# Layer 3 of an adjacency and expert kernel: activations as the stationary operand in place of weights, output by nodes

## Chip, cores and metric

One core of a Trainium2 chip. The time is device microseconds of one execution, as the median of several. Engines: PE (TensorE, with its weight loads as PEld), DVE (VectorE), ACT (ScalarE), POOL (GpSimd) and SP (SyncE, which here issues nearly all DMAs).

## What is computed

128 batches of 128 nodes with 256 features pass a gated graph layer and then a mixture of 8 experts of three linear layers each, all in f32.

```
x = x + gnn(layernorm(x), adj, ...)               # gives x1
n2 = layernorm(x)
w  = softmax(mean(n2, over batches) @ Wr + br)    # per node, 8 experts
h  = relu(bn1(einsum('bfd,edh->bfeh', n2, W1) + b1))
h  = relu(bn2(einsum('bfeh,ehk->bfek', h, W2) + b2))
y  = einsum('bfeh,ehd->bfed', h, Wo) + bo         # layer 3
x  = x + einsum('bfed,fe->bfd', y, w)
```

The softmax needs the mean over all batches, so layer 3's sum over experts can only begin when every batch has passed layer normalisation. f32 products come from the PE's faster type fp32r: each operand is split into a rounded high part and a low rest, and hi x hi, low weights x high activations and high weights x low activations are summed.

## The kernel before

Four batches form a block: R = 512 columns (4 batches x 128 nodes), NQ = 32 blocks. KC = 2 halves of 128 features. A unit is one expert of one block; there are NU = 256.

**First part** (`slot`, lines 1052 to 1080 on PE): for each block the graph layer, and for each unit layer 1 and layer 2. Activations lie by features: partitions are features, columns are nodes. `layer` (line 974) issues, for each half h of the output features and each half c of the input, matmuls with a 128x128 piece of weights as the stationary operand and 512 columns of activations as the moving one: high weights (L980), low weights (L982), and high weights with the activations' low part (L988). Twelve matmuls of 512 columns make a layer of a unit. The relu'd result of layer 2, z2, goes to DRAM, 512 KB per unit, and so does x1 (512 KB per block). ACT does the relu (L496), DVE splits (L798, L800). Near the end of this part, in the slot with s = NQ, come the mean (`feat`, L1018), the softmax, the spread of its weights (L1037) and `mix_bo` (L1045), which mixes bo by them.

**Second part, layer 3** (`out_tiles`, `tile`): for each block d and expert e, SP loads z2 into a ring of four (`load_z2`), DVE multiplies it by the expert's weight (`weigh`, L855), ACT copies the high part (`h2_hi`, L586), DVE subtracts for the low part (`split_lo`, L863), and PE runs `layer3`: twelve matmuls of 512 columns with Wo's pieces as stationary operand. All eight experts add up in two banks of PSUM (2 par and 2 par + 1, par being d's parity), which ACT has seeded with the mixed bo (`seed_bo`, L630). `start=False` everywhere makes the matmuls add to that seed. The sum comes out by features, whereas the output must be by nodes: ACT copies it to yT (`copy_yT`, L639), PE turns it with eight 128x128 transposes (`y_transposes`, L1107) into banks 4 to 7, and DVE adds x1 (`output`, L904), in the tile of x1 itself, which SP then stores. These steps of block d - 1 lie in block d: copy_yT behind h2_hi of e = 0, the transposes behind layer3 of e = 1, output behind split_lo of e = 4, the store at e = 6.

Each engine's order is what its own program writes; semaphores join them. h2h and h2l have two buffers each: h2_hi(n) and split_lo(n) wait for layer3(n - 2). PE waits for h2h at the start of a unit and for h2l behind its first four matmuls.

Of the kernel before, what the change touches and what calls it, by code (L numbers as in the profile page):

```python
# [11 lines left out]
P = 128  # L12
# [4 lines left out]
def adj_ffn_kernel(  # L17
# [49 lines left out]
    with ExitStack() as ctx:  # L67
# [15 lines left out]
        w_hi = sb("w_hi", [P, NL, E * WCOLS], F32R)  # L83
        w_lo = sb("w_lo", [P, NL, E * WCOLS], F32R)
# [14 lines left out]
        bo_mixT = sb("bo_mixT", [P, KC, N])  # L99
# [58 lines left out]
        yT = sb("yT", [P, KC, Q, N])  # L158
# [58 lines left out]
        s_bomix = sem("bo_mixT_psum_ready")  # L217
        s_bc = sem("w_broadcast_psum_ready")
        s_wb = [sem(f"w_broadcast_ready{i}") for i in range(2)]
        s_bo = sem("bo_mixT_ready")  # L220
        s_boseed = sem("bo_mixT_seeded")
# [6 lines left out]
        s_yT = sem("yT_ready")  # L228
        s_y = sem("y_transposed")
        s_x1in = [sem(f"x1_loaded{i}") for i in range(2)]  # L230
        s_out = sem("out_ready")
        s_outst = [sem(f"out_stored{i}") for i in range(2)]
# [66 lines left out]
        def _(sp):  # L299
# [27 lines left out]

            sp.dma_start(adj_sb[:], adj).then_inc(s_adj_in, 16)
# [19 lines left out]
            def slot(s, par):  # L348
                u0 = (s - 1) * E
                for u in range(E):  # L350
# [11 lines left out]
                    if u == 4 and at(s, NQ):  # L362

                        sp.wait_ge(s_x1st, NQ * 16)
                        sp.wait_ge(s_acc, NQ + 1)
                        sp.wait_ge(s_xT, NQ * KC)
                        sp.wait_ge(s_zst[0], NQ * 16)
                        sp.wait_ge(s_zst[1], NQ * 16)
                        for n in range(ZRING):
                            load_z2(n, n)  # L370

# [4 lines left out]
            def load_x1(t, par):  # L376

                if some(t - 2):
                    sp.wait_ge(s_outst[par], half_count(t - 2, par))
                sp.dma_start(x1_in[par][:].rearrange("p q d -> p (q d)"),  # L380
                             x1_dram[bass.ds(t, 1), :, :].rearrange("a n c -> n (a c)")).then_inc(s_x1in[par], 16)

            def store(t, par):
# [3 lines left out]
                             x1_in[par][:]).then_inc(s_outst[par], 16)  # L387

            def tile(d, par):
                for e in range(E):  # L390
# [7 lines left out]
                    if e == 1:  # L398
                        load_x1(d, par)
                    if e == 6 and some(d - 1):  # L400
                        store(d - 1, 1 - par)
# [5 lines left out]
                         x1_in[1][:, 0:2, :]).then_inc(s_outst[1], 16)  # L407
            sp.wait_ge(s_last, 16)
            sp.wait_ge(s_outst[0], NQ // 2 * 16)
            sp.wait_ge(s_outst[1], NQ // 2 * 16)  # L410
# [60 lines left out]
        def _(act):  # L471
# [156 lines left out]
            def seed_bo(par):  # L628

                nc.scalar.activation(bank[:, 2 * par:2 * par + 2, :].rearrange("p k (q n) -> p k q n", n=N),  # L630
                                     bo_mixT[:, :, None, :].to_broadcast([P, KC, Q, N]),
                                     ACT.Copy).then_inc(s_boseed, 1)
# [10 lines left out]
            relu2(NU - 2, E - 2)  # L643
            act.wait_ge(s_bo, 1)
            act.wait_ge(s_z1, NU * KC)
            seed_bo(0)
            relu2(NU - 1, E - 1)

            def tile(d, par):
                for e in range(E):  # L650
                    if some(d - 1) or e > 0:
                        h2_hi(d * E + e, e)
                    if e == 0 and some(d - 1):
                        copy_yT(d - 1, 1 - par)
                    if e == 1 and some(d + 1, NQ):
                        if some(d - 1):
                            act.wait_ge(s_yT, d)
                        else:
                            act.wait_ge(s_z2, NU * KC)
                        seed_bo(1 - par)  # L660
# [3 lines left out]
            act.wait_ge(s_y, NQ - 1)  # L664
            for c in range(KC):
                act.wait_ge(s_l3, NU + c)
                nc.scalar.activation(yT[:, c].rearrange("p q n -> p (q n)"), bank[:, 2 + c, :],
                                     ACT.Copy).then_inc(s_yT, 1)
            act.wait_ge(s_out, NQ + 1)
            act.dma_start(out[(NQ - 1) * Q + 2:NQ * Q, :, :].rearrange("b n d -> n b d"),  # L670
                          x1_in[1][:, 2:4, :]).then_inc(s_last, 16)
# [3 lines left out]
        def _(dve):  # L675
# [190 lines left out]
            def softmax(u):  # L866
# [32 lines left out]
            def output(d, par):  # L899

                dve.wait_ge(s_y, d + 1)
                dve.wait_ge(s_x1in[par], half_count(d, par))
                rows = x1_in[par][:].rearrange("p q d -> p (q d)")
                nc.vector.tensor_tensor(rows, bank[:, 4 + 2 * par:6 + 2 * par, :].rearrange("p k c -> p (k c)"), rows,  # L904
                                        ALU.add).then_inc(s_out, 1)

            def tile(d, par):
                for e in range(E):
# [5 lines left out]
                    if e == 4 and some(d - 1):  # L914
# [4 lines left out]
            dve.wait_ge(s_x1in[1], half_count(NQ - 1, 1))  # L919
            for half in range(2):  # L920
                dve.wait_ge(s_y, NQ + half)
                rows = x1_in[1][:, 2 * half:2 * half + 2, :].rearrange("p q d -> p (q d)")
# [232 lines left out]
```

## Times and profile before

| | us |
|---|---|
| median of 3 runs | 2273.96 (2272.52 to 2274.71) |
| the profiled execution | 2273.56 |
| its span | 2271.8 |
| PE busy | 2240.7 (99%) |
| weight loads busy | 1857.9 (82%) |
| DVE busy | 1632.7 (72%) |
| ACT busy | 1383.2 (61%) |
| granted TensorE clock, mean | 0.993 |

Busy is the time in which an engine has at least one instruction under way. PE's matmuls are pipelined: a record is longer than the distance to the next start, and the end of it is modelled. A weight load (PEld) of one matmul runs beside the matmul ahead of it. The time of a plain f32 matmul is that of two instructions in the records.

### The profile page before, as it was taken

Reading aid. Unit: us, or ns where it says so; the run is one execution under the profiler, and the core shown is the slowest. Engines: PE = TensorE matmul, PEld = TensorE weight load, DVE = VectorE, ACT = ScalarE, POOL = GpSimd, SP = SyncE. Lnnn points to the kernel's source line nnn. Section 1 sums busy time; section 2 is a strip of 40 time slices with the busy share of each in tenths; the row PEclk is TensorE's granted clock in tenths of the full one; section 3 lists DMA queues with packets and bytes.
Section 4 is the critical chain, followed back from the end, with each engine's and each line's share of the span. In section 5 each row is a group of like instructions: output and inputs, shape, how many; then the busy total and the mean of one; then the engine's idle time right before and its main releaser. Section 6 shows DMA issues by size and latency. Waiting matters only on the chain.

```text
span 2271.8 us, 33098 instructions
## 1 busy us (share of the span) xinstructions
PE 2240.7 (99%) x10206; PEld 1857.9 (82%) x10206; DVE 1632.7 (72%) x2891; ACT 1383.2 (61%) x2015; POOL 126.3 (6%) x268
## 2 busy tenths in 40 slices
PE   5999999999999999999999999999999999999999
PEld 4888888888888888888888888878888888888887
DVE  7766666666666666666666666548888888888887
ACT  4767667676676766776677767665444444444443
POOL 2100001000010001000010000000000000000000
PEclk7999999999999999999999999999999999999999
DMA  3332222232233223232232322336676767676765
GB/s 117 125 116 112 111 110 114 108 120 111 102 120 117 114 102 120 111 120 103 109 120 107 114 111 116 125 140 217 227 239 223 240 222 241 221 241 221 240 221 194
DMA packets 125360, 343.08 MB, mean 151 GB/s; under 512 B 11498, under 2 KB 51602, under 8 KB 125330
## 3 DMA queue, kind: packets, MB, share of 16 engines
q1 hardware_dynamic: 123762, 341.78, 42.5%
q10 hardware_dynamic: 1568, 0.92, 0.1%
q8 instruction: 16, 0.26, 0.0%
q14 instruction: 14, 0.11, 0.0%
HBM read 174.88 MB, written 167.77 MB: 151 GB/s over the span
## 4 chain that ended last, share of the span: by engine, by line
PE 98%; DVE 0%; ACT 0%; issue 0%; DVEq 0%
PE bank L980 31%; PE bank L982 31%; PE bank L988 31%; PE bank L972 2%; PE bank L954 1%; PE bank L1107 1%; PE bank L964 1%; DVE h1l L800 0%; ACT x_buf L540 0%; PE bank L1018 0%; PE bank L1037 0%; DVE h1h L798 0%; DVE w_lo L709 0%; ACT h2h L586 0%; PE bank L1045 0%
## 5 line engine op out<-in xcount | busy, mean ns | idle before, releaser
L496 ACT ACTIVATE z<-bank,bn_shift,bn_scale 128x512 f32<-128x512 f32 x1024 | 785.6, 777 | 459.2 <-PE bank L988 456.1
L798 DVE CAST h1h<-z 128x1024 fp32r<-128x1024 f32 x256 | 177.4, 693 | 511.8 <-PE bank L988 508.4
L586 ACT ACTIVATE h2h<-z2d 128x1024 fp32r<-128x1024 f32 x256 | 271.0, 1058 | 343.6 <-PE bank L988 338.4
L980 PE MATMUL bank<-h1h,w_hi 128*128 128x512 f32 x1024 | 410.9, 401 | 0.4 <-ACT z L496 0.4
L980 PE MATMUL bank<-h2h,w_hi 128*128 128x512 f32 x1024 | 401.2, 392 | 0.0
L980 PE MATMUL bank<-xh,w_hi 128*128 128x512 f32 x1024 | 399.6, 390 | 0.7 <-ACT xh L520 0.7
L982 PE MATMUL bank<-h1h,w_lo 128*128 128x512 f32 x1024 | 399.3, 390 | 0.0
L982 PE MATMUL bank<-xh,w_lo 128*128 128x512 f32 x1024 | 399.3, 390 | 0.0
L982 PE MATMUL bank<-h2h,w_lo 128*128 128x512 f32 x1024 | 398.7, 389 | 0.0
L863 DVE TENSOR_TENSOR h2l<-z2d,h2h 128x1024 fp32r<-128x1024 f32 x256 | 313.0, 1223 | 92.5 <-ACT h2h L586 88.7
L800 DVE TENSOR_TENSOR h1l<-z,h1h 128x1024 fp32r<-128x1024 f32 x256 | 313.9, 1226 | 8.7
L988 PE MATMUL bank<-xl,w_hi 128*128 128x512 f32 x1024 | 316.5, 390 | 0.0
L988 PE MATMUL bank<-h2l,w_hi 128*128 128x512 f32 x1024 | 315.6, 389 | 0.0
L988 PE MATMUL bank<-h1l,w_hi 128*128 128x512 f32 x1024 | 315.3, 389 | 0.0
L855 DVE TENSOR_TENSOR z2d<-z2d,w_bcast 128x1024 f32<-128x1024 f32 x256 | 311.8, 1218 | 2.3 <-DMA z2d<-z_scratch 2.0
L980 PEld LDWEIGHTS bank<-xh,w_hi 128*128 128x128 f32 x1024 | 192.7, 188 | 41.1 <-ACT xh L520 1.1
L988 PEld LDWEIGHTS bank<-h1l,w_hi 128*128 128x128 f32 x1024 | 192.2, 188 | 41.0
L988 PEld LDWEIGHTS bank<-xl,w_hi 128*128 128x128 f32 x1024 | 192.8, 188 | 40.2
L982 PEld LDWEIGHTS bank<-xh,w_lo 128*128 128x128 f32 x1024 | 192.8, 188 | 40.0
L988 PEld LDWEIGHTS bank<-h2l,w_hi 128*128 128x128 f32 x1024 | 191.1, 188 | 41.3
L982 PEld LDWEIGHTS bank<-h2h,w_lo 128*128 128x128 f32 x1024 | 192.3, 188 | 39.0
L980 PEld LDWEIGHTS bank<-h2h,w_hi 128*128 128x128 f32 x1024 | 192.3, 188 | 39.0
(96 smaller groups left out, 1806.7 us busy)
## 6 DMA issues: line engine op xcount, KB each, us to landing
z_scratch<-z SPq DMA_DIRECT2D x256, 512.0 KB, 2.6
z2d<-z_scratch SPq DMA_DIRECT2D x256, 512.0 KB, 4.0
x_ring<-in_x_dram SPq DMA_DIRECT2D x32, 512.0 KB, 4.2
x_scratch<-x_ring SPq DMA_DIRECT2D x32, 512.0 KB, 3.4
x_in<-x_scratch SPq DMA_DIRECT2D x32, 512.0 KB, 4.9
out_dram<-x_in SPq DMA_DIRECT2D x31, 512.0 KB, 4.8
w_raw<-in_L_ffn_W_dram SPq DMA_DIRECT2D x16, 256.0 KB, 2.8
w_raw<-in_L_ffn_Wo_dram SPq DMA_DIRECT2D x8, 256.0 KB, 3.1
```

What stands on the lines that cost most here:

```text
L496: return nc.scalar.activation(z, bank[:, b, :], ACT.Relu, bias=bn_shift[:, layer, i:i + 1], scale=bn_scale[:, layer, i:i + 1])
L586: nc.scalar.activation(h2h[:, e % 2, :], z2d[:, e % ZRING, :], ACT.Copy).then_inc(s_h2h, 1)
L798: nc.vector.tensor_copy(h1h[:, par], z1[:, par]).then_inc(s_h1h, 1)
L800: nc.vector.tensor_tensor(h1l[:, par], z1[:, par], h1h[:, par].bitcast(F32), ALU.subtract).then_inc(s_h1l, 1)
L855: nc.vector.tensor_tensor(z, z, w_bcast[:, e:e + 1, :].to_broadcast([P, KC * Q, N]), ALU.mult).then_inc(s_zw, 1)
L863: nc.vector.tensor_tensor(h2l[:, e % 2, :], z2d[:, e % ZRING, :], h2h[:, e % 2, :].bitcast(F32), ALU.subtract).then_inc(s_h2l, 1)
L954: ins = nc.tensor.transpose(bank[:, 7 - c, q * N:(q + 1) * N], x2_buf[:, q, c * P:(c + 1) * P], ident[:])
L964: ins = nc.tensor.transpose(bank[:, 6, q * P:(q + 1) * P], mix[:, q * P:(q + 1) * P], ident[:])
L972: ins = nc.tensor.matmul(out_ps[:, q], mixT[:, q * P:(q + 1) * P], h_ring[:, par, q, :], start=False, stop=True, skip_group_check=True)
L980: nc.tensor.matmul(dst, w_at(w_hi, n, e, c, h), hi[:, rows], start=(not seeded and c == 0), stop=False, skip_group_check=seeded)
L982: nc.tensor.matmul(dst, w_at(w_lo, n, e, c, h), hi[:, rows], start=False, stop=False, skip_group_check=seeded)
L988: ins = nc.tensor.matmul(dst, w_at(w_hi, n, e, c, h), lo[:, rows], start=False, stop=(last and c == KC - 1), skip_group_check=seeded)
```

## The change

Layer 3 turns its operands round. The stationary operand is now a 128x128 piece of h2 (128 features x the 128 nodes of one batch), and the rows of Wo stream past it, so that the result has nodes as partitions and the 256 output features as columns. The high and low weights lie in one tensor `w_parts`, and one matmul streams both, 2 x 256 columns, into the two halves of a bank: columns 0 to 255 collect the products with high weights, 256 to 511 those with low weights. The product with h2's low part takes the high weights alone, 256 columns. Each batch of the block has a bank of its own, so a block takes four banks, and two blocks all eight.

The seeds are now x1 (first half of each bank) and the mixed bo (second half), written by ACT for block d + 1 behind h2_hi of e = 3. At the end of a block ACT copies the second halves to x_out (`copy_half`) and DVE adds the first halves (`output`, now behind split_lo of e = 1). SP stores x_out at e = 4 and loads x1 one block earlier. No transposes, no yT. bo is mixed directly by nodes in one matmul, DVE copies it one step earlier (u = 6), and `write_banks` issues two matmuls into banks 6 and 7 so that all of their columns have been written by PE before they are seeded.

```diff
-        w_hi = sb("w_hi", [P, NL, E * WCOLS], F32R)
-        w_lo = sb("w_lo", [P, NL, E * WCOLS], F32R)
+        w_parts = sb("w_parts", [P, 2, NL, E * WCOLS], F32R)
+        w_hi, w_lo = w_parts[:, 0], w_parts[:, 1]
...
-                    if e == 1:
-                        load_x1(d, par)
-                    if e == 6 and some(d - 1):
-                        store(d - 1, 1 - par)
+                    if e == 1 and some(d - 1) and some(d + 1, NQ):
+                        sp.wait_ge(s_seed, d)
+                        load_x1(d + 1, 1 - par)
+                    if e == 4 and some(d - 1):
+                        store(d - 1)
...
-            def copy_yT(d, par):
-
+            def seed(d, par):
+
+                first = 4 * (1 - par)
+                act.wait_ge(s_x1in[par], half_count(d, par))
+                if some(d - 2):
+                    act.wait_ge(s_out, d - 1)
+                nc.scalar.activation(bank[:, first:first + 4, 0:D], x1_in[par][:], ACT.Copy)
+                nc.scalar.activation(bank[:, first:first + 4, D:2 * D], bo_mix[:, None, :].to_broadcast([P, Q, D]),
+                                     ACT.Copy).then_inc(s_seed, 1)
...
+            def copy_half(d, par):
+
+                first = 4 * (1 - par)
                 act.wait_ge(s_l3, d * E + E)
                 if some(d - 1):
-                    act.wait_ge(s_y, d)
-                nc.scalar.activation(yT[:].rearrange("p c q n -> p (c q n)"),
-                                     bank[:, 2 * par:2 * par + 2, :].rearrange("p k c -> p (k c)"),
-                                     ACT.Copy).then_inc(s_yT, 1)
...
+                    act.wait_ge(s_outst, d * 16)
+                nc.scalar.activation(x_out[:], bank[:, first:first + 4, D:2 * D], ACT.Copy).then_inc(s_half, 1)
...
-                if u == 7:
+                if u == 6:
                     dve.wait_ge(s_bomix, 1)
-                    nc.vector.tensor_copy(bo_mixT[:].rearrange("p c n -> p (c n)"),
-                                          bank[:, 6, 0:KC * N]).then_inc(s_bo, 1)
+                    nc.vector.tensor_copy(bo_mix[:], bank[:, 6, 0:D]).then_inc(s_bo, 1)
...
+                dve.wait_ge(s_half, d + 1)
+                nc.vector.tensor_tensor(x_out[:], bank[:, first:first + 4, 0:D], x_out[:], ALU.add).then_inc(s_out, 1)
...
-                    if e == 4 and some(d - 1):
+                    if e == 1 and some(d - 1):
                         output(d - 1, 1 - par)
...
+            def write_banks():
+
+                pe.wait_ge(s_bo, 1)
+                pe.wait_ge(s_whi, 1)
+                for b in (6, 7):
+                    ins = nc.tensor.matmul(bank[:, b, :], w_at(w_hi, 0, 0, 0, 0), w_hi[:, 0, 0:R], start=True, stop=True)
+                ins.then_inc(s_fresh, 1)
...
+                first = 4 * (1 - par)
                 pe.wait_ge(s_h2h, n + 1)
                 if e == 0:
-                    pe.wait_ge(s_boseed, d + 1)
+                    pe.wait_ge(s_seed, d + 1)
                 if e == 0 and at(d, 0):
                     pe.wait_ge(s_wlo, NW + E)
-                for h in range(KC):
-                    ins = layer(2, e, h, bank[:, 2 * par + h, :], h2h[:, e % 2], h2l[:, e % 2], s_h2l, n + 1,
-                                seeded=True, last=(e == E - 1))
-                    if h == KC - 1 or (at(d, NQ - 1) and e == E - 1):
-                        ins.then_inc(s_l3, 1)
...
                 for q in range(Q):
                     for c in range(KC):
-                        o = (q % 2) * D + c * P
-                        ins = nc.tensor.transpose(bank[:, 4 + 2 * par + q // 2, o:o + P], yT[:, c, q, :], ident[:])
-                ins.then_inc(s_y, 1)
+                        cols = slice(c * R + q * N, c * R + q * N + N)
+                        o = (e * KC + c) * D
+                        nc.tensor.matmul(bank[:, first + q, :].rearrange("p (k d) -> p k d", d=D),
+                                         h2h[:, e % 2, cols], w_parts[:, :, 2, o:o + D], start=False, stop=False,
+                                         skip_group_check=True)
+                pe.wait_ge(s_h2l, n + 1)
+                for q in range(Q):
+                    for c in range(KC):
+                        cols = slice(c * R + q * N, c * R + q * N + N)
+                        o = (e * KC + c) * D
+                        ins = nc.tensor.matmul(bank[:, first + q, 0:D], h2l[:, e % 2, cols], w_hi[:, 2, o:o + D],
+                                               start=False, stop=(e == E - 1 and c == KC - 1), skip_group_check=True)
+                ins.then_inc(s_l3, 1)
```

Where the order moves. PE, from unit e = 1 of block 1 to the next unit, before; `ident,yT` are the transposes of block 0:

```order
L980 MATMUL bank<-h2h,w_hi 128x512 [waits h2_hi_ready]
L982 MATMUL bank<-h2h,w_lo 128x512
L980 MATMUL bank<-h2h,w_hi 128x512
L982 MATMUL bank<-h2h,w_lo 128x512
L988 MATMUL bank<-h2l,w_hi 128x512 [waits h2_lo_ready]
...
L1107 MATMUL bank<-ident,yT 128x128 [waits w_broadcast_ready0,w_broadcast_ready1,bo_mixT_ready,yT_ready]
L1107 MATMUL bank<-ident,yT 128x128 x7
L980 MATMUL bank<-h2h,w_hi 128x512 [waits h2_hi_ready]
```

The same place now, with the last unit of one block and the first of the next:

```order
L1097 MATMUL bank<-w_parts,h2h 128x512 [waits h2_hi_ready]
L1097 MATMUL bank<-w_parts,h2h 128x512 x7
L1105 MATMUL bank<-w_parts,h2l 128x256 [waits h2_lo_ready]
L1105 MATMUL bank<-w_parts,h2l 128x256 x7
L1097 MATMUL bank<-w_parts,h2h 128x512 [waits output_banks_seeded,h2_hi_ready]
L1097 MATMUL bank<-w_parts,h2h 128x512 x7
```

A unit has 16 matmuls instead of 12, the wait for h2l lies behind eight of them instead of four, and the transposes are gone. ACT, from h2_hi of e = 0 of block 30 on, before:

```order
L586 ACTIVATE h2h<-z2d 128x1024 [waits layer3_summed,z2_weighted]
L639 ACTIVATE yT<-bank 128x1024 [waits y_transposed,layer3_summed]
L586 ACTIVATE h2h<-z2d 128x1024 [waits layer3_summed,z2_weighted]
L630 ACTIVATE bank<-bo_mixT 128x1024 [waits yT_ready]
L586 ACTIVATE h2h<-z2d 128x1024 [waits layer3_summed,z2_weighted] x7
```

and now:

```order
L585 ACTIVATE h2h<-z2d 128x1024 [waits layer3_summed,z2_weighted]
L649 ACTIVATE x_out<-bank 128x1024 [waits out_stored,layer3_summed]
L585 ACTIVATE h2h<-z2d 128x1024 [waits layer3_summed,z2_weighted] x3
L633 ACTIVATE bank<-x_in 128x4x256 [waits out_ready,x1_loaded1]
L634 ACTIVATE bank<-bo_mix 128x4x256
L585 ACTIVATE h2h<-z2d 128x1024 [waits layer3_summed,z2_weighted] x5
```

The copy keeps its place, and the seed, now of two instructions, moves two units back and waits for x1's load and DVE's output instead of the copy.

## Rows read from the trace of the kernel before

**Rows 1.** The page: busy time, and the longest chain by line.

```profile
PE 2240.7 (99%) x10206; PEld 1857.9 (82%) x10206; DVE 1632.7 (72%) x2891; ACT 1383.2 (61%) x2015; POOL 126.3 (6%) x268
...
PE 98%; DVE 0%; ACT 0%; issue 0%; DVEq 0%
```

**Rows 2.** Busy us by stretch: length, engines, granted clock, DMA share, GB/s.

```profile
44.00:45.00 1.00, 1.00 (x3) 0.79 (x3) 0.96 (x4) 0.89 (x4) 0.00 (x0) 0.50 0.00 0
...
1500.00:2200.00 700.00, 698.50 (x3192) 577.86 (x3191) 595.37 (x524) 325.51 (x331) 0.00 (x0) 1.00 0.69 228
```

**Rows 3.** Groups, 1545 to 2255 us: count, busy us, mean ns, idle before.

```profile
L980 PE MATMUL bank<-h2h,w_hi 128*128 128x512 f32 x1003 | 393.0, 392 | 0.0
...
L863 DVE TENSOR_TENSOR h2l<-z2d,h2h 128x1024 fp32r<-128x1024 f32 x251 | 306.9, 1223 | 89.8 <-ACT h2h L586 85.9
L855 DVE TENSOR_TENSOR z2d<-z2d,w_bcast 128x1024 f32<-128x1024 f32 x251 | 305.8, 1218 | 2.3 <-DMA z2d<-z_scratch 2.0
L586 ACT ACTIVATE h2h<-z2d 128x1024 fp32r<-128x1024 f32 x251 | 265.7, 1058 | 338.7 <-PE bank L988 333.4 <-DVE z2d L855 5.1
...
L904 DVE TENSOR_TENSOR x_in<-bank,x_in 128x1024 f32<-128x1024 f32 x30 | 36.5, 1218 | 0.0
...
L639 ACT ACTIVATE yT<-bank 128x1024 f32<-128x1024 f32 x31 | 31.9, 1029 | 51.1 <-PE bank L988 51.1
L630 ACT ACTIVATE bank<-bo_mixT 128x1024 f32<-128x1024 f32 x30 | 30.6, 1021 | 0.0
```

**Rows 4.** The chain in order of time: start, us, engine, line, count.

```profile
1033.12 1.73 PE bank L972 x8
...
1491.00 1.78 PE bank L1018 x16
...
1591.81 0.87 PE bank L1107 x8
1614.48 0.87 PE bank L1107 x8
```

**Rows 5.** PE's timeline around one block's transposes: start us, length us.

```profile
1795.68 1.03 PE L1107 MATMUL bank<-ident,yT 128*128 128x128 f32 x8
1796.47 0.48 PE L980 MATMUL bank<-h2h,w_hi 128*128 128x512 f32 x1
1796.78 0.40 PE L982 MATMUL bank<-h2h,w_lo 128*128 128x512 f32 x1
```

**Rows 6.** Timeline of the weight loads: warm-up, logits, behind the transposes.

```profile
6.70 5.33 PEld L936 LDWEIGHTS bank<-ident 128*128 128x128 f32 x47 [0.32 <-issue]
...
1501.60 0.52 PEld L1030 LDWEIGHTS bank<-wr_sb,featT 128*128 128x128 f32 x4
...
1796.44 0.19 PEld L980 LDWEIGHTS bank<-h2h,w_hi 128*128 128x128 f32 x1
1796.55 0.19 PEld L982 LDWEIGHTS bank<-h2h,w_lo 128*128 128x128 f32 x1
```

**Rows 7.** PE's timeline at the lower clock, first matmuls of layer 1.

```profile
44.65 0.63 PE L980 MATMUL bank<-xh,w_hi 128*128 128x512 f32 x1
45.07 0.63 PE L982 MATMUL bank<-xh,w_lo 128*128 128x512 f32 x1
```

**Rows 8.** Timeline where layer 3 begins.

```profile
1532.38 0.69 DVE L709 TENSOR_TENSOR w_lo<-w_raw,w_hi 128x512 fp32r<-128x512 f32 x1
...
1532.96 0.39 PE L980 MATMUL bank<-h1h,w_hi 128*128 128x512 f32 x1
...
1539.35 1.03 ACT L630 ACTIVATE bank<-bo_mixT 128x1024 f32<-128x1024 f32 x1
...
1541.76 0.39 PE L980 MATMUL bank<-h2h,w_hi 128*128 128x512 f32 x1
```

**Rows 9.** Timeline of the tail.

```profile
2265.85 0.62 PE L988 MATMUL bank<-h2l,w_hi 128*128 128x512 f32 x2
...
2266.51 0.60 ACT L667 ACTIVATE yT<-bank 128x512 f32<-128x512 f32 x1 [0.71 <-PE bank L988]
...
2269.03 0.42 ACTq L670 DMA_DIRECT2D out_dram<-x_in  x1
```

More of the change, by code:

```diff
@@ L374, in _, with store @@
             spill(NU - 1, 1)
[L376 to L383, printed above, removed]
+            def store(t):
                 sp.wait_ge(s_out, t + 1)
                 sp.dma_start(out[bass.ds(t * Q, Q), :, :].rearrange("b n d -> n b d"),
-                             x1_in[par][:]).then_inc(s_outst[par], 16)
+                             x_out[:]).then_inc(s_outst, 16)
             def tile(d, par):
@@ L653, in tile @@
                     if e == 0 and some(d - 1):
[L654 to L658, printed above, removed]
+                        copy_half(d - 1, 1 - par)
+                    if e == 3 and some(d + 1, NQ):
+                        if at(d, 0):
+                            act.wait_ge(s_z1, NU * KC)
                             act.wait_ge(s_z2, NU * KC)
-                        seed_bo(1 - par)
+                        seed(d + 1, 1 - par)
             out_tiles(act, tile)
[L664 to L668, printed above, removed]
+            act.wait_ge(s_l3, NU)
+            act.wait_ge(s_outst, (NQ - 1) * 16)
+            for half in range(2):
+                nc.scalar.activation(x_out[:, 2 * half:2 * half + 2, :], bank[:, 2 * half:2 * half + 2, D:2 * D],
+                                     ACT.Copy).then_inc(s_half, 1)
             act.wait_ge(s_out, NQ + 1)
             act.dma_start(out[(NQ - 1) * Q + 2:NQ * Q, :, :].rearrange("b n d -> n b d"),
-                          x1_in[1][:, 2:4, :]).then_inc(s_last, 16)
+                          x_out[:, 2:4, :]).then_inc(s_last, 16)
         @block.vector
@@ L974, in messages, with layer @@
                 ins.then_inc(s_msg, 1)
-            def layer(n, e, h, dst, hi, lo, lo_sem, lo_count, seeded=False, last=True):
+            def layer(n, e, h, dst, hi, lo, lo_sem, lo_count):
                 for c in range(KC):
                     rows = slice(c * R, (c + 1) * R)
-                    nc.tensor.matmul(dst, w_at(w_hi, n, e, c, h), hi[:, rows], start=(not seeded and c == 0),
-                                     stop=False, skip_group_check=seeded)
-                    nc.tensor.matmul(dst, w_at(w_lo, n, e, c, h), hi[:, rows], start=False, stop=False,
-                                     skip_group_check=seeded)
+                    nc.tensor.matmul(dst, w_at(w_hi, n, e, c, h), hi[:, rows], start=(c == 0),
+                                     stop=False)
+                    nc.tensor.matmul(dst, w_at(w_lo, n, e, c, h), hi[:, rows], start=False, stop=False)
                 if h == 0:
@@ L1043, in mix_bo @@
                 pe.wait_ge(s_soft, 6)
-                for c in range(KC):
-                    ins = nc.tensor.matmul(bank[:, 6, c * N:(c + 1) * N], bo_sb[:, c * P:(c + 1) * P], wT[:],
-                                           start=True, stop=True)
-                ins.then_inc(s_bomix, 1)
+                nc.tensor.matmul(bank[:, 6, 0:D], wT[:], bo_sb[:], start=True, stop=True).then_inc(s_bomix, 1)
+            def write_banks():
[4 more added lines that the diff above has]
+                ins.then_inc(s_fresh, 1)
             def slot(s, par):
```

75 lines of the change are left out of this document (27 added, 48 removed).

## Prediction

> **What bounds the kernel now.** I read the page first. PE is busy 99% of the span and the chain of work that ended last is PE's for 98% [rows 1]. PE's busy time counts pipelined matmuls whose ends are modelled, so it alone would prove little. The busy time by stretch says the same for layer 3 in particular: from 1500 to 2200 us PE was without work for 1.5 us of 700, at a granted clock of 1.00, while DVE had 595 us and ACT 326 us of work [rows 2]. So in layer 3 (1541.8 us to the end) a nanosecond on a matmul is a nanosecond on the span, and DVE and ACT have room. The groups of layer 3 [rows 3] give the work of one unit (one expert of one block of four batches, 256 in all): twelve matmuls of 512 columns, one h2_hi on ACT, one weigh and one split_lo on DVE. Once per block come eight transposes on PE, two copies on ACT and one add on DVE.
>
> PE's real pace is not the 390 ns of its records but the distance between starts. The chain in order of time shows the eight transposes of two blocks in succession 22.67 us apart (1591.81 and 1614.48), each time for 0.87 us [rows 4]. 21.80 us are left for 96 matmuls: 227.1 ns each. A unit is 12 x 227.1 = 2725 ns.
>
> **Part 1: the transposes go.** Eight per block for 0.87 us [rows 4]. The timeline agrees: from the first transpose to the second matmul behind them are 1.10 us, 0.227 of it for the matmul between [rows 5]. 31 blocks: -27.0 us. The last block's transposes lie in the tail (part 4). No wait is late in their place: they waited for nothing.
>
> **Part 2: the matmuls of layer 3.** Per unit twelve matmuls of 512 columns become eight of 512 (stationary h2h, moving high and low weights) and eight of 256 (stationary h2l, moving high weights). The columns streamed are the same, 6144. Four loads of the stationary operand and four matmuls more are issued. So everything hangs on p, what one fp32r matmul of 256 columns with a load of its own costs. The trace of before has none. The nearest rows:
> - The load. A load's record is 188 ns, yet 47 loads of the warm-up take 5.33 us: (5.33 - 0.19) / 46 = 112 ns from start to start. Four loads of matmuls with only 8 columns are (0.52 - 0.19) / 3 = 110 ns apart. Two loads for fp32r matmuls behind the transposes start at 1796.44 and 1796.55, 110 ns apart too [rows 6]. Feat's 16 plain f32 matmuls of 128 columns take 1.78 us on the chain, 111 ns each [rows 4]. So about 111 ns is the floor for p, and the rest of the 188 ns overlaps the next load.
> - The stream. While the granted clock was 0.50 (1.2 GHz) [rows 2], 512 columns took from 44.65 to 45.07 us [rows 7], within rounding the 427 ns of 512 / 1.2 with nothing on top. At 2.4 GHz the stream is 213.3 ns and the measured 227.1 has 13.8 ns on top. If this is a price per matmul, p = 106.7 + 13.8 = 120.5. If it is a slower rate per column, p = 113.5.
> - Plain f32 messages: eight matmul instructions in 1.73 us, 216 ns each [rows 4], only 3 ns over 512 cycles. Feat, with half that time of streaming, is 4 to 5 ns over. There the excess did not halve with the stream, so I take the price per matmul, 120.5, and keep 111 and 113.5 as the lower end. The upper end is the messages' 216 ns (they too have 256 columns) or the full 227.1.
>
> Sum: 256 x (8 x 227.1 + 8 x 120.5 - 12 x 227.1) ns = 256 x 55.6 ns = +14.2 us. At 113.5 it is 0, at 111 it is -5.2 us. The moving operand of the eight long ones comes in two runs of 256, 48 KB apart in each partition, into one bank in a row. I cost this at nothing, since weights and activations were read at the same pace.
>
> On the floor: the rows give 111 ns from load to load. The Trainium skill ("TensorE: Matmul & The Clock Gate", LDWEIGHTS) has columns / 1.2 for a load, 107 ns for 128, as long as the 256 columns stream; a rule that speaks against short matmuls with loads of their own. The trace agrees within 4 ns. Its back-to-back gap (N / 2.4 + 2.5 ns, an estimate from that page) would make 512 columns 215.8 and 256 columns 109.2 ns, and part 2 would be +2.7 us. The measured 227.1 contradicts that for this operand type, so the rows decide.
>
> **Part 3: waits, ACT, DVE, SP in the blocks.** ACT gains one instruction of 1024 elements per block: copy_half takes the place of copy_yT and two seeds that of seed_bo. A copy from PSUM is 1.03 us, a seed into it 1.02 [rows 3]. ACT has 326 us of work in 700 [rows 2], so 32 x 1.02 us is covered by its idle time before h2_hi. What stands behind: at e = 0, copy_half starts when PE ends the block, some 0.25 us into the new one, ends at 1.3, and h2_hi of the next unit at 2.3 us, where PE needs it at 2.8. The seeds stand behind h2_hi(e = 3), which runs while PE is in unit e = 2 and ends 1.3 us into it. They end at 3.3 us and h2_hi(e = 4) at 4.3 us, where PE needs it at 5.5. PE waits for h2l only after eight long matmuls, at 1.8 us of a unit, where before it was after four, at 0.9. DVE keeps 17 instructions per block (16 at 1.22 us, output at 1.22 [rows 3]): 20.8 us in a block of 22.2, and less in fact since neighbours overlap (595 us recorded where the sum is over 630). Output moves from e = 4 to e = 1, where split_lo(e = 2) ends at 7.0 to 7.2 us and is due at 7.4. That is the tightest place. It costs nothing if it holds, and up to 0.3 us per block (10 us) if not. SP stores at e = 4 when output is done (about 4.8 us; SP comes there after 9), and load_x1 waits for a seed made in the block before: z2's loads are not held up, and the bytes are the same.
>
> **Part 4: the ends.** write_banks issues two matmuls of 512 columns (0.45 us) behind layer 1 of the last unit, at 1532.96 us, and waits for bo_mix. That copy now stands behind DVE's w_lo, which starts at 1532.38 and takes 0.69 us [rows 8], so it ends near 1533.45: 0.5 us of wait. Together +0.95 us. The first block needs two seeds, not one, ahead of layer 3. ACT was free for them at 1539.35 [rows 8]; they end at 1541.3, layer 3 starts at 1541.76, so nothing. In the tail, the last matmul starts at 2265.85 + 0.62 - 0.39 = 2266.08 and ACT's store is issued at 2269.03 [rows 9]; between lie a copy, four transposes and two adds. Now it is two copies of 0.60 us and an add of 0.65: -0.5 us.
>
> **The sum.** -27.0 + 14.2 + 0.95 - 0.5 = -12.4 us, against the profiled execution's own 2273.56 us (its span is 2271.8; the median shown is 2273.96, 0.4 us more): 2261.2 us.
>
> **Rivals.**
> - A. As above, p = 120.5: 2261 us. Chance 0.47.
> - B. The excess is per column, or only the load's floor counts: p = 113.5 gives 2247, p = 111 gives 2242. For it: the price is nowhere seen to be fixed for fp32r. Chance 0.23.
> - C. The change of length costs: behind feat's or the transposes' short matmuls the next 512-column one took 310 ns and not 227 (1796.47 to 1796.78 [rows 5]). I have put these 84 ns into the 111 ns of the short ones. If they come on top once per unit, 256 x 84 ns = +21.5 us: 2283 us, slower than before. Between this and A lies p = 126.5, where gain and loss cancel (26.6 us / 256 + 908.4 = 8p). Chance 0.10.
> - D. The loads take their recorded 188 ns each without overlap when matmuls are short. In this mechanism 16 loads a unit are 3008 ns, longer than 2725. Averaged over the unit: 256 x 283 ns - 26.6 = +45.9, 2319 us. If the long ones can't lend their slack, p = 188 and 2399 us. Against it: the starts 110 ns apart in [rows 6]. Chance 0.07. The Trainium skill ("Perfetto Trace Analysis", Identifying the Most-Contended Engine) reads TensorE's headroom from the busy share of loads, 82% before [rows 1], which is this result.
> - E. A 256-column matmul is no faster than the messages' 216 ns or than 227: 2457 to 2480 us. The messages' rows speak for it, but there each matmul is two instructions of plain f32, which stream longer per column. Chance 0.04.
> - F. The waits of part 3 decide after all, some 10 us: 2271 us, no change. Chance 0.05. For the rest, 0.04, A's gain is cut to 5 us or so.
>
> **How the numbers follow.** A measurement of this kernel tells 0.2% (4.5 us) from no change. Faster by more: A, B and the rest, 0.74. Within: F, 0.05. Slower by more: C, D, E, 0.21. The likeliest is A: 2261 us. The range goes from B's lower end, 2242, to C with a little on top, 2285. D and E are left out, and a part of C.
>
> **What would show it.** In the profile after: no transposes of yT; in layer 3 starts of the long matmuls 227 ns apart, of the short ones 120 (A), 113 (B), 188 or more (D, E), and a unit of 2.78 us (A), 2.72 (B), 2.86 (C), over 3.0 (D). The load group of the short ones should keep its 188 ns with starts 110 to 120 ns apart. PE's idle time should name neither h2h nor h2l nor the seeds. One wait of 0.5 us for DVE's bo_mix at write_banks. The forecast fails if the group of short matmuls has a pace of over 126 ns, or if long ones change their own pace with h2 as the stationary operand or with a moving operand in two runs.

## The result, and the profile after

| | before | after |
|---|---|---|
| median | 2273.82 us (2272.52 to 2274.71, 5 runs) | 2264.44 us (2263.88 to 2265.25, 5 runs) |
| profiled execution, its span | 2273.56, 2271.8 us | 2264.49, 2262.7 us |

The ratio is 0.9959 with a 95% interval of 0.9945 to 0.9974: 9.4 us faster. The forecast was 12.4 us faster, 2261.2 us, with a range of 2242 to 2285.

The page of the kernel after, busy time and longest chain, as [rows 1]:

```profile
PE 2231.3 (99%) x10974; PEld 1885.9 (83%) x10974; DVE 1631.4 (72%) x2891; ACT 1413.5 (62%) x2047; POOL 126.4 (6%) x268
...
PE 97%; DVE 0%; ACT 0%; issue 0%; DVEq 0%
```

PE is still the bound. It has 768 matmul records more and 9.4 us less of busy time, and ACT has 30 us more of work. By stretch, as [rows 2]:

```profile
1560.00:2200.00 640.00, 640.00 (x3667) 563.21 (x3666) 563.62 (x488) 321.62 (x317) 0.00 (x0) 1.00 0.72 234
```

In these 640 us of layer 3 PE is never idle. Groups of layer 3, as [rows 3], 1545 to 2250 us:

```profile
L1097 PE MATMUL bank<-w_parts,h2h 128*128 128x512 f32 x2019 | 505.7, 392 | 0.0
...
L864 DVE TENSOR_TENSOR h2l<-z2d,h2h 128x1024 fp32r<-128x1024 f32 x253 | 309.3, 1223 | 80.3 <-ACT h2h L585 80.1
...
L1105 PE MATMUL bank<-w_parts,h2l 128*128 128x256 f32 x2022 | 282.0, 282 | 0.0
L1105 PEld LDWEIGHTS bank<-w_parts,h2l 128*128 128x128 f32 x2020 | 275.6, 190 | 19.6
L585 ACT ACTIVATE h2h<-z2d 128x1024 fp32r<-128x1024 f32 x253 | 268.0, 1059 | 298.1 <-PE bank L1105 249.6 <-DVE z2d L856 48.5
...
L634 ACT ACTIVATE bank<-bo_mix 128x1024 f32<-128x1024 f32 x31 | 31.3, 1008 | 0.0
L633 ACT ACTIVATE bank<-x_in 128x1024 f32<-128x1024 f32 x31 | 31.2, 1008 | 0.0
```

The long matmuls keep a record of 392 ns, the short ones have one of 282 ns, and a load is 190 ns as before. What counts are the starts. PE's timeline of the kernel after, where layer 3 begins and in the middle of it, which stands for [rows 5] and [rows 8]:

```profile
1542.74 1.98 PE L1097 MATMUL bank<-w_parts,h2h 128*128 128x512 f32 x8
1544.55 1.11 PE L1105 MATMUL bank<-w_parts,h2l 128*128 128x256 f32 x8
1545.50 2.00 PE L1097 MATMUL bank<-w_parts,h2h 128*128 128x512 f32 x8
...
1701.93 2.00 PE L1097 MATMUL bank<-w_parts,h2h 128*128 128x512 f32 x8
1703.77 1.12 PE L1105 MATMUL bank<-w_parts,h2l 128*128 128x256 f32 x8
1704.72 2.00 PE L1097 MATMUL bank<-w_parts,h2h 128*128 128x512 f32 x8
...
1710.31 2.00 PE L1097 MATMUL bank<-w_parts,h2h 128*128 128x512 f32 x8
```

A unit in the middle takes (1710.31 - 1701.93) / 3 = 2.793 us, 1.84 for the long part and 0.95 for the short one. The first unit, with no short ones ahead of it, takes 2.76 us: 1.81 and 0.95. The loads of that stretch:

```profile
1703.55 1.13 PEld L1105 LDWEIGHTS bank<-w_parts,h2l 128*128 128x128 f32 x8
```

The first two loads are a long matmul apart (0.23 us), so the others are (1.13 - 0.19 - 0.23) / 6 = 118 ns apart, with records of 190 ns that overlap.

### The profile page after: what moved, and what is told of

Its sections match the earlier page's. It is cut to its first block, busy times and chain, and to the rows that moved or that the text cites. A ratio compares the mean times of both kernels' runs of the same rounds, so it can differ in the third digit from the quotient of the medians.

```text
span 2262.7 us, 34647 instructions
## 1 busy us (share of the span) xinstructions
PE 2231.3 (99%) x10974; PEld 1885.9 (83%) x10974; DVE 1631.4 (72%) x2891; ACT 1413.5 (62%) x2047; POOL 126.4 (6%) x268
## 4 chain that ended last, share of the span: by engine, by line
PE 97%; DVE 0%; ACT 0%; issue 0%; DVEq 0%
PE bank L1097 21%; PE bank L977 20%; PE bank L979 20%; PE bank L984 20%; PE bank L1105 11%; PE bank L969 2%; PE bank L951 1%; PE bank L961 1%; DVE h1l L801 0%; DVE h1h L799 0%; ACT x_buf L539 0%; DVE w_parts L710 0%; PE bank L1014 0%; PE bank L1033 0%; ACT h2h L585 0%
## 5 line engine op out<-in xcount | busy, mean ns | idle before, releaser
L1097 PE MATMUL bank<-w_parts,h2h 128*128 128x512 f32 x2048 | 512.8, 392 | 0.0
L1097 PEld LDWEIGHTS bank<-w_parts,h2h 128*128 128x128 f32 x2048 | 368.4, 189 | 65.9
L977 PE MATMUL bank<-h1h,w_parts 128*128 128x512 f32 x1024 | 411.0, 401 | 0.4 <-ACT z L495 0.4
L977 PE MATMUL bank<-xh,w_parts 128*128 128x512 f32 x1024 | 399.6, 390 | 0.7 <-ACT xh L519 0.7
L979 PE MATMUL bank<-h1h,w_parts 128*128 128x512 f32 x1024 | 399.4, 390 | 0.0
L979 PE MATMUL bank<-xh,w_parts 128*128 128x512 f32 x1024 | 399.1, 390 | 0.0
L984 PE MATMUL bank<-xl,w_parts 128*128 128x512 f32 x1024 | 316.0, 390 | 0.0
L984 PE MATMUL bank<-h1l,w_parts 128*128 128x512 f32 x1024 | 315.3, 389 | 0.0
L1105 PEld LDWEIGHTS bank<-w_parts,h2l 128*128 128x128 f32 x2048 | 279.4, 190 | 19.9
L1105 PE MATMUL bank<-w_parts,h2l 128*128 128x256 f32 x2048 | 285.6, 282 | 0.0
L977 PEld LDWEIGHTS bank<-xh,w_parts 128*128 128x128 f32 x1024 | 192.8, 188 | 41.0 <-ACT xh L519 1.1
L984 PEld LDWEIGHTS bank<-h1l,w_parts 128*128 128x128 f32 x1024 | 192.2, 188 | 41.1
L979 PEld LDWEIGHTS bank<-xh,w_parts 128*128 128x128 f32 x1024 | 192.8, 188 | 39.9
L984 PEld LDWEIGHTS bank<-xl,w_parts 128*128 128x128 f32 x1024 | 192.5, 188 | 40.0
L977 PEld LDWEIGHTS bank<-h1h,w_parts 128*128 128x128 f32 x1024 | 192.4, 188 | 39.0 <-issue 1.4
L979 PEld LDWEIGHTS bank<-h1h,w_parts 128*128 128x128 f32 x1024 | 192.6, 188 | 37.8
```

Source lines behind the costliest of these rows:

```text
L977: nc.tensor.matmul(dst, w_at(w_hi, n, e, c, h), hi[:, rows], start=(c == 0), stop=False)
L979: nc.tensor.matmul(dst, w_at(w_lo, n, e, c, h), hi[:, rows], start=False, stop=False)
L984: ins = nc.tensor.matmul(dst, w_at(w_hi, n, e, c, h), lo[:, rows], start=False, stop=(c == KC - 1))
L1097: nc.tensor.matmul(bank[:, first + q, :].rearrange("p (k d) -> p k d", d=D), h2h[:, e % 2, cols], w_parts[:, :, 2, o:o + D], start=False, ...
L1105: ins = nc.tensor.matmul(bank[:, first + q, 0:D], h2l[:, e % 2, cols], w_hi[:, 2, o:o + D], start=False, stop=(e == E - 1 and c == KC - 1) ...
```

## Experiments

All times below are to be compared with 2264.4 us (kernel after) or 2273.8 us (before). Runs without an interval are one profiled execution each. Three prices come out of them, and I give them here so that the runs read more easily: L = 226.6 ns for a long matmul among long ones, S = 120.0 ns for one of 256 columns, and a **turn**, what a unit takes beyond these prices each time that long ones follow short ones.

**1. Two runs or one.** The high and the low weights of each piece side by side:

```diff
-        w_parts = sb("w_parts", [P, 2, NL, E * WCOLS], F32R)
+        w_parts = sb("w_parts", [P, NL, E * KC, 2, D], F32R)
-                                         h2h[:, e % 2, cols], w_parts[:, :, 2, o:o + D], ...
+                                         h2h[:, e % 2, cols], w_parts[:, 2, e * KC + c].rearrange("p k d -> p (k d)"), ...
```

> The changed kernel with the high and low weights of a piece lying side by side (512 columns in one run), nothing else. In its profile a unit of layer 3 takes 2.793 us where 2.781 was forecast: the eight long matmuls take 1.84 us (230 ns each, not 227), the eight short ones 0.95 us (119 ns, not 120.5). But the very first unit of layer 3 has long ones at 226.6 ns. Theory H (handover): a long matmul behind short ones starts late, about 27 ns per unit, and the two runs cost nothing: long part still 1.84 us, 2264.4 us as the changed kernel. Theory T (two runs): each long matmul pays 3.5 ns for the jump between the runs: long part 1.81 us, 256 x 0.028 = -7 us, 2257 us.

2264.45 us (5 runs; ratio to before 0.9961, 0.9947 to 0.9975). Timeline of this kernel:

```profile
1701.32 2.00 PE L1096 MATMUL bank<-w_parts,h2h 128*128 128x512 f32 x8
1703.16 1.12 PE L1104 MATMUL bank<-w_parts,h2l 128*128 128x256 f32 x8
1704.11 2.00 PE L1096 MATMUL bank<-w_parts,h2h 128*128 128x512 f32 x8
```

The long part is still 1.84 us. Theory T is out: the jump of the moving operand costs nothing, as the prediction had it.

**2. No short ones.** The eight short matmuls make way for four long ones:

```diff
+                        if c == 0:
+                            continue
-                        ins = nc.tensor.matmul(bank[:, first + q, 0:D], h2l[:, e % 2, cols], w_hi[:, 2, o:o + D],
+                        ins = nc.tensor.matmul(bank[:, first + q, :].rearrange("p (k d) -> p k d", d=D),
+                                               h2l[:, e % 2, cols], w_parts[:, :, 2, o:o + D],
...
```

> The changed kernel with the eight short matmuls of a unit replaced by four of 512 columns (stationary h2l of the second feature half, both weight parts), so a unit is twelve long matmuls with h2 as stationary operand and the moving operand in two runs. It leaves out half of the product with h2's low part and adds another. H: no short ones, so all at 226.6 to 227.1 ns, unit 2.72 us, 256 x -0.074 = -19 us, 2245.5 us. T: 230 ns each, unit 2.76 us, -8 us, 2256 us. If h2 as the stationary operand were the cost, the same as T.

2246.4 us. From its timeline:

```profile
1701.11 1.98 PE L1097 MATMUL bank<-w_parts,h2h 128*128 128x512 f32 x8
1702.92 1.07 PE L1107 MATMUL bank<-w_parts,h2l 128*128 128x512 f32 x4
1703.83 1.98 PE L1097 MATMUL bank<-w_parts,h2h 128*128 128x512 f32 x8
```

The unit is 2.72 us, 12 x 226.6. Activations as the stationary operand cost nothing either. So the extra 0.03 us of the long part comes with the short ones.

**3. More turns.** Four long, four pairs of long and short, four short:

```diff
...
+                for i in range(4):
+                    long(i)
+                pe.wait_ge(s_h2l, n + 1)
+                for i in range(4):
+                    long(4 + i)
+                    short(i)
+                for i in range(4):
+                    ins = short(4 + i)
...
```

> The changed kernel with long and short matmuls of a unit mixed: four long, then four times a long and a short, then four short; the same matmuls, but four changes from short to long per unit instead of one. H: three more changes at 27 ns, 256 x 0.081 = +21 us, about 2285 us, unit 2.87 us. T: no change, 2264 us, unit 2.79. Rival C of the prediction (84 ns for each change): +64 us, 2329 us. If the late start is the same however short the run of short ones, H's number holds; if it grows with the run it is smaller.

2284.8 us, H's number, but not for H's reason. PE's timeline around a block's third unit, e = 2, and two rows of its waits (engine, line, waited for: us in all, times, longest):

```profile
1800.60 1.09 PE L1097 MATMUL bank<-w_parts,h2h 128*128 128x512 f32 x4
1801.93 0.50 PE L1097 MATMUL bank<-w_parts,h2h 128*128 128x512 f32 x1 [0.24 <-DVE h2l L864]
...
1803.90 1.31 PE L1097 MATMUL bank<-w_parts,h2h 128*128 128x512 f32 x5
...
1812.33 1.32 PE L1097 MATMUL bank<-w_parts,h2h 128*128 128x512 f32 x5
```

```profile
PEld bank L1097 <- DVE h2l L864: 20.9, 31, 0.7
...
PE bank L1097 <- DVE h2l L864: 7.5, 31, 0.3
```

A usual unit, from three in a row, is (1812.33 - 1803.90) / 3 = 2.81 us, only 0.02 above 2.793. The unit with the wait took from 1800.60 to 1803.90, 3.30 us, 0.49 more than the usual. 31 x 0.49 = 15 us, and 256 x 0.02 = 5 us: 20 us together. The order needs h2l after four long matmuls (0.9 us), and with output now at e = 1 DVE has it later than that once per block. A fixed 27 ns per turn is refuted; that the total agreed was chance. The starts one by one tell where a turn lies. In the kernel after, from 1710.31 us on, the eight long ones take 234, 236, 228, 232, 231, 227, 227 and 226 ns to the next start, the eight short ones 114, 119 and then 120 each. The long part pays 28 ns and the short part gets 7 back, some 20 ns net.

**4. The transposes' price.** The kernel before with one transpose per block instead of eight:

```diff
-                for q in range(Q):
-                    for c in range(KC):
-                        o = (q % 2) * D + c * P
-                        ins = nc.tensor.transpose(bank[:, 4 + 2 * par + q // 2, o:o + P], yT[:, c, q, :], ident[:])
+                ins = nc.tensor.transpose(bank[:, 4 + 2 * par, 0:P], yT[:, 0, 0, :], ident[:])
```

> The kernel before with one transpose per block in the place of eight (seven eighths of the output are not turned, so not right). This prices part 1 of the prediction by itself. If the transposes cost what the chain says, 0.87 / 8 = 109 ns each, 31 x 7 x 0.109 = -23.6 us from 2273.8: 2250 us. If they hid a wait that comes up in their place, less: 2255 to 2274 us, with idle time of PE named.

2249.6 us, -24 us. Nothing came up in their place: the waits of this run name none of PE's.

**5. The price of 256 columns alone.** Every long matmul in two halves:

```diff
-                        nc.tensor.matmul(bank[:, first + q, :].rearrange("p (k d) -> p k d", d=D),
-                                         h2h[:, e % 2, cols], w_parts[:, :, 2, o:o + D], ...
+                        for part in range(2):
+                            nc.tensor.matmul(bank[:, first + q, part * D:part * D + D], h2h[:, e % 2, cols],
+                                             w_parts[:, part, 2, o:o + D], ...
```

> The changed kernel with each long matmul of layer 3 split into its two halves (high weights, low weights), so a unit is 24 matmuls of 256 columns with 24 loads and nothing else; same result. It measures p of the prediction without neighbours of another length. The interleaved run showed a unit of 2.815 us where its three more changes of length should have made it 2.87 (the rest of its 20 us was PE waiting for h2l, once per block), so a change does not cost a fixed 27 ns; rather some four long matmuls behind a short one take 7 ns more each. If a short one is 119.2 ns: unit 2.861 us, 256 x 0.068 = +17 us, 2282 us. If the true price of a short one is 122.5 ns (all of the excess over 8 x 226.6 put on them): unit 2.94 us, +38 us, 2302 us.

2286.2 us. Timeline:

```profile
1700.66 2.08 PE L1098 MATMUL bank<-w_parts,h2h 128*128 128x256 f32 x16
1702.58 1.12 PE L1106 MATMUL bank<-w_parts,h2l 128*128 128x256 f32 x8
1703.54 2.08 PE L1098 MATMUL bank<-w_parts,h2h 128*128 128x256 f32 x16
```

The unit is 2.88 us, 24 x 120.0 ns: S. It lies between the two expectations and nearer to the first.

**6. Fixed price or rate.** All 16 matmuls with 384 columns (two runs of 192: `w_parts[:, :, 2, o:o + 192]`).

> The changed kernel with all 16 matmuls of a unit 384 columns long (two runs of 192; a quarter of the columns of the output is left out, and the low part meets both weight parts). All have the same length, so no changes. It tells a price per matmul from a rate per column: 160 + 13.5 = 173.5 ns, unit 2.776 us, -4 us, 2260 us; or 384 x 0.4427 = 170.0 ns, unit 2.720 us, -19 us, 2246 us.

2263.5 us. Timeline at the start of a block and where it stumbles, and the wait:

```profile
1746.04 1.55 PE L1097 MATMUL bank<-w_parts,h2h 128*128 128x384 f32 x8
...
1748.81 1.55 PE L1097 MATMUL bank<-w_parts,h2h 128*128 128x384 f32 x8
1750.23 1.66 PE L1105 MATMUL bank<-w_parts,h2l 128*128 128x384 f32 x8
1751.73 1.55 PE L1097 MATMUL bank<-w_parts,h2h 128*128 128x384 f32 x8
```

```profile
PEld bank L1105 <- DVE h2l L864: 5.3, 28, 0.2
```

Undisturbed units are 2.77 us, 173 ns each. Together with all_256 and all_long: 226.6 = 213.3 + 13.3, 173 = 160 + 13, 120.0 = 106.7 + 13.3. At 2.4 GHz the price is fixed for these three lengths, 13.3 ns per fp32r matmul, and not a rate. Each of these matmuls has a load of its own, so no run tells whether the price is the matmul's or the load's. The time is 3.5 us above the expectation since the unit at 1748.81 took 2.92 us: h2l is due there after 1.39 us and DVE isn't ready. Its split_lo ends at 1750.18, and the second matmul that reads h2l starts 0.34 us behind that end.

**7. Shorter than a load.** Short ones of 128 columns (`w_hi[:, 2, o:o + P]`).

> The changed kernel with the short matmuls of 128 columns in place of 256 (half of the product with h2's low part is left out). Theory of the prediction: the load of the stationary operand sets a floor of 110 ns, so a short one is hardly cheaper: unit 8 x 226.6 + 8 x 110 + 27 = 2.72 us, -19 us, 2246 us. If there is no such floor, a short one is 53.3 + 13 = 66 ns, PE's unit 2.37 us, and DVE's 17 instructions at 1.135 us per block bound it at 2.41: -98 us, 2166 us.

2252.4 us. Timeline:

```profile
1701.82 2.07 PE L1097 MATMUL bank<-w_parts,h2h 128*128 128x512 f32 x8
1703.72 1.00 PE L1105 MATMUL bank<-w_parts,h2l 128*128 128x128 f32 x8
1704.57 2.07 PE L1097 MATMUL bank<-w_parts,h2h 128*128 128x512 f32 x8
...
1710.06 0.68 PE L1097 MATMUL bank<-w_parts,h2h 128*128 128x512 f32 x2
```

The unit is (1710.06 - 1701.82) / 3 = 2.747 us. The floor is there: half the columns save 0.046 us a unit and not 0.43. The starts of the short ones are 0.85 / 8 = 106 ns apart, but the long part behind them takes 1.90 us instead of 1.81. That is the picture of [rows 5], where the first gap behind the transposes was 310 ns. Over 8 x 226.6 the short ones come to (2747 - 1813) / 8 = 117 ns each, not 110. The 106 is a mean: in the trace the second short one starts 59 ns behind the first, the others 110 to 114 ns apart.

**8. Longer than a load.** Short ones of 320 columns (two runs of 160).

> The changed kernel with the eight short matmuls of a unit 320 columns long (two runs of 160; it adds a part of a product that isn't wanted). Prices so far: 13.3 ns on top of N / 2.4 whatever N (all_256, all_384), so 146.6 ns for one of 320. The turn from short to long cost 20 ns a unit in the changed kernel (2.793 us against 8 x 226.6 + 8 x 120.0 = 2.773), and 52 to 57 ns with shorts of 128, which sit on the load's floor. Theory L (loads): a turn costs because behind a run of matmuls as short as a load the loads are late; with 320 columns a load has 37 ns of slack, and the unit is 8 x 226.6 + 8 x 146.6 = 2.986 us, +49 us, 2314 us. Theory C2 (any change of length costs): unit 3.006 us, +54.5 us, 2319 us.

2315.9 us. Timeline:

```profile
1701.56 1.99 PE L1097 MATMUL bank<-w_parts,h2h 128*128 128x512 f32 x8
...
1704.56 1.99 PE L1097 MATMUL bank<-w_parts,h2h 128*128 128x512 f32 x8
...
1707.55 1.99 PE L1097 MATMUL bank<-w_parts,h2h 128*128 128x512 f32 x8
```

The unit, 2.993 us by the trace's median, is 7 ns above the 2.986 of theory L and 13 below C2's 3.006. So a turn behind eight short ones costs about 55 ns with 128 columns (against 110 each), 20 ns with 256 and 7 ns with 320. It shrinks as the short matmul gets longer than the load, which speaks for L, though not to nothing; that late loads are the cause isn't shown.

**9. Towards a faster version.** Two edits: short matmuls first in e = 5 and 7, and the banks prepared without a wait.

```diff
+                for part in ((short, long) if e in (5, 7) else (long, short)):
+                    ins = part()
...
-                nc.tensor.matmul(bank[:, 6, 0:D], wT[:], bo_sb[:], start=True, stop=True).then_inc(s_bomix, 1)
+                nc.tensor.matmul(bank[:, 7, 0:D], wT[:], bo_sb[:], start=True, stop=True).then_inc(s_bomix, 1)
+            def write_bank6():                      # ahead of mix_bo
+                nc.tensor.matmul(bank[:, 6, :], w_at(w_hi, 0, 0, 0, 0), w_hi[:, 0, 0:R], start=True, stop=True)
+            def write_half7():                      # behind mix_bo
+                nc.tensor.matmul(bank[:, 7, D:2 * D], w_at(w_hi, 0, 0, 0, 0), w_hi[:, 0, 0:D], start=False, stop=True,
...
```

> A candidate to be faster than both: the changed kernel with (1) in units e = 5 and 7 the short matmuls ahead of the long ones, where the trace shows h2l ready before the unit begins (six changes from short to long in a block instead of eight), and (2) the banks prepared without a wait: bank 6 is written in PE's idle time before mix_bo, mix_bo goes to the first half of bank 7 and a matmul of 256 columns writes its second half, so the 0.33 us of wait and most of the matmuls of write_banks go. (1) 32 x 2 x 27 ns = -1.7 us, (2) -0.9 us: 2261.8 us. Rival: PE waits for h2l in e = 5 or 7, shown as idle time, and eats the gain: 2264 us or more.

2263.88 us (5 runs; ratio to before 0.9958, 0.9944 to 0.9972; span 2262.1). And the second edit by itself:

> The changed kernel with the second of the two edits of fewer_turns alone: banks 6 and 7 made ready around mix_bo, without the wait for bo_mix. In fewer_turns layer 3 began at 1541.48 and not 1542.74 us, 1.26 us earlier, but the span was only 0.6 us shorter, so its first edit (short matmuls first in e = 5 and 7) cost 0.65 us rather than gaining 1.7. If so: 2264.4 - 1.3 = 2263.2 us, span 2261.4. If the missing 0.65 us lies elsewhere: 2263.9, span 2262.1.

2263.73 us (5 runs; ratio to before 0.9957, 0.9944 to 0.9971; span 2261.9). First row of layer 3 in banks_only:

```profile
1541.95 1.98 PE L1102 MATMUL bank<-w_parts,h2h 128*128 128x512 f32 x8
```

From here to the end are 2261.9 - 1541.95 = 719.95 us, in the kernel after 2262.7 - 1542.74 = 719.96, and in fewer_turns, whose layer 3 began at 1541.48, 720.6. So the first edit made layer 3 0.65 us longer, not shorter. The reason is the rival of its expectation, waits for h2l, and not the turns. Timeline of fewer_turns, from the short ones of e = 4 and 5 on, with the split_lo of e = 7:

```profile
1711.16 2.08 PE L1113 MATMUL bank<-w_parts,h2l 128*128 128x256 f32 x16
1713.07 3.82 PE L1102 MATMUL bank<-w_parts,h2h 128*128 128x512 f32 x16
1716.73 2.11 PE L1113 MATMUL bank<-w_parts,h2l 128*128 128x256 f32 x16
1718.67 3.82 PE L1102 MATMUL bank<-w_parts,h2h 128*128 128x512 f32 x16
...
1716.27 1.23 DVE L865 TENSOR_TENSOR h2l<-z2d,h2h 128x1024 fp32r<-128x1024 f32 x1 [0.44 <-ACT h2h L585]
```

Sixteen long ones behind sixteen short ones take 3.65 us by the trace's starts, 0.03 over 16 x 226.6, which is what the eight long ones of the kernel after pay. So a turn costs the same behind sixteen short ones as behind eight. But the second sixteen short ones take 1.94 us and the first 1.91. The split_lo of e = 7 had waited for h2_hi, which waits for layer3 of e = 5, and that now ends with its long ones. It ends at 1717.50, and the second short one of e = 7 starts 0.34 us later, the distance that all_384 showed. The one ahead of it had started on time. In front of e = 7 that costs 0.03 us in nearly every block; at 1600 and 2231 us, where z2 came late and split_lo with it, single waits cost 0.35 and 0.68 us. Over the 64 runs of sixteen the waits add up to 1.9 us, and the turns saved give back 1.3. The expected 2263.2 us missed because the 0.47 us between the two starts were not the edit's: 0.4 us of them are there at 1523 us, ahead of anything that the two kernels do differently. The second edit shortened the span by 0.8 us, and the median by 0.7 us with ranges that overlap (2263.34 to 2264.19 against 2263.88 to 2265.25). Counted from the same matmul of layer 1 near 1499 us, layer 3 begins 1.04 us earlier than in the kernel after; the executions differ by 0.25 us up to there. It is the fastest version that was run that computes everything, but by less than a measurement tells.

## Why the prediction held, and where it was off

The direction, the bound and the form of the sum held; the gain was 9.1 us between the profiled executions and not 12.4. Step by step:

- **What bounds.** Right. PE is never idle in 640 us of layer 3.
- **Part 1, transposes.** -27.0 us forecast. A unit of the kernel before is 12 x 226.6 = 2719 ns, so of the 22.67 us of a block 0.91 belong to the transposes: -28.4 us for 31. The chain's 0.87 us left 0.04 us of their cost in the pace of 227.1. one_transpose confirms the price.
- **Part 2, p.** Right, and the choice between the lower ends with it: 120.0 against the 120.5 that I took, a price per matmul (all_256, all_384). Rival B is out. Rivals D and E are out too: the loads' 190 ns overlap, 118 ns apart. The loads were busy for 83% of the 700 us of [rows 2]; at that rate sixteen a unit would need 3.0 us, and the unit takes 2.79, with the loads busy for 563 of 640 us, 88%. In all_256 they were busy for all of the 640 us from 1560 on, and its matmuls were still 120.0 ns apart. The Trainium skill ("Perfetto Trace Analysis", Identifying the Most-Contended Engine) judges TensorE's headroom by MFU and by this busy share of the loads. The share was no limit in these runs, since records of 190 ns overlap.
- **Part 2, the step that failed.** "I have put these 84 ns into the 111 ns of the short ones": I let the long matmul behind short ones cost nothing of its own. It costs 20 ns a unit: 2793 against 8 x 226.6 + 8 x 120.0 = 2773. That is +5.2 us. It is rival C's mechanism at a quarter of its price, since C took the 84 ns of matmuls that sit on the load's floor. Where the 20 ns come from is not shown, only that a turn costs more with shorter short ones (short128) and less with longer ones (short320). In all part 2 came to 256 x (2793 - 2719) ns = +19.0 us, where +14.2 was forecast.
- **Part 3, waits.** Right for PE. In the kernel after, the block with its copy at 1744.11 us has split_lo of e = 2 from 1749.53 for 1.22 us. It ends at 1750.75; its unit starts at 1749.42 and needs h2l after 1.84 us, at 1751.26. That is 0.5 us ahead of the first short matmul, but not all of it is to spare. Its load already starts at 1751.04, 0.29 us behind split_lo's end. And where PE was held up (all_384, fewer_turns), the second short one started 0.34 us behind that end; here it starts 0.63 us behind it. So some 0.3 us were left, inside the forecast's 0.2 to 0.4. Two runs show what the cover is worth: with h2l due after 0.9 us of a unit, PE lost 0.5 us per block (interleave), with 1.39 us 0.15 us (all_384). Output could move to e = 1 only because the wait for h2l moved too. ACT now waits 48.5 us for DVE's weigh, which it did for 5.1 before. DVE in turn waits 80 us for ACT's h2h, 86 before, and PE waits for neither.
- **Part 4, ends.** Layer 3 begins at 1542.74 instead of 1541.76, +0.98 (forecast +0.95), and this is where it is lost:

```profile
1532.40 0.61 PE L984 MATMUL bank<-xl,w_parts 128*128 128x512 f32 x2
...
1532.88 0.42 DVE L894 COPY bo_mix<-bank 128x256 f32<-128x256 f32 x1
...
1533.35 0.73 PE L1047 MATMUL bank<-w_parts 128*128 128x512 f32 x2 [0.33 <-DVE bo_mix L894]
```

  The two matmuls of L984 take 0.23 us each, so the next could start at 1532.86, and it started at 1533.35: the wait is the 0.5 us of the forecast (the row's 0.33 counts from the modelled end of a record). From there to layer 2 are 0.57 us, not 0.45. That the sum is 0.98 and not 1.07 is the execution's doing, which was 0.11 us ahead at 1532.40.

  The tail, as [rows 9]:

```profile
2256.85 1.11 PE L1105 MATMUL bank<-w_parts,h2l 128*128 128x256 f32 x8
2258.00 1.08 ACT L668 ACTIVATE x_out<-bank 128x512 f32<-128x512 f32 x2 [4.46 <-PE bank L1105]
2259.95 0.42 ACTq L671 DMA_DIRECT2D out_dram<-x_out  x1
```

  The last matmul starts at 2256.85 + 1.11 - 0.28 = 2257.68, the store 2.27 us later, where it was 2.95. With the last matmul's own 0.11 us taken off, -0.6 us (forecast -0.5).
- **The sum.** +19.0 - 28.4 + 1.0 - 0.6 = -9.0 us, against 9.1 us between the spans. Of the 3.3 us that the forecast was off, 5.2 are the turn, less 1.4 of the transposes and 0.5 of the 13.3 ns taken as 13.8.

## What to carry to other kernels

- Swapping the operands to spare a transposition is paid for in matmuls: the streamed columns may be the same, but each further fp32r matmul had a price of 13.3 ns here. Count instructions, not only columns, and keep the streamed operand longer than a load.
- Price a short matmul together with what stands behind it. The starts of a run of short ones looked cheaper (106 ns with 128 columns) than they are (117 ns), and the rest turned up in the gaps of the long ones.
- A wait that moves later inside a unit is slack that another step may use. Before the order is changed again, check who lives on that slack; the interleaved order lost 15 us by it while its matmuls lost 5, and fewer_turns lost 1.9 us by it where its turns gained 1.3.

## What the runs showed of the hardware

- At 2.4 GHz fp32r matmuls of N columns with a load each were N / 2.4 + 13.3 ns apart: 226.6, 173 and 120.0 ns for 512, 384 and 256 columns. At 1.2 GHz 512 columns took 0.42 to 0.43 us with nothing on top that rounding would show [rows 7].
- The floor that the load sets is soft. A matmul of 128 columns came to 117 ns, and only three more than that for twice the columns. The Trainium skill ("TensorE: Matmul & The Clock Gate", LDWEIGHTS) puts the load at columns / 1.2, 107 ns for 128; the runs agree that something near it limits, and show some 10 ns more when long matmuls follow.
- A turn from short to long costs 7 ns (320 columns, or one single short matmul in the interleaved order), 20 ns (256) or about 55 ns (128, over 110 each), spread over several of the long ones behind. Sixteen short ones ahead made it no dearer (fewer_turns). Why it is spread stays open: no run took the loads apart from the matmuls.
- A wait for DVE holds PE up for longer than until the end of DVE's record: in all_384 the first matmul that read h2l started 0.06 us behind the end of split_lo, and the second 0.34 us behind it. fewer_turns shows the same 0.34 us.
- Neither a moving operand in two runs 48 KB apart nor the choice of weights or activations as the stationary operand changed the pace.
